# A graph convolution on one core: chunks of 512 places, two a group, become chunks of 256 places, three a group

## The chip, the core and the metric

The kernel runs on one core of a Trainium2 chip. The core has five engines with queues of their own: TensorE (PE, with its weight loads PEld), VectorE (DVE), ScalarE (ACT), GpSimd (POOL) and SyncE (SP, which here only issues DMAs), and 16 DMA engines. They meet through semaphores alone. The metric is the device time of one execution in microseconds (us), the median of several runs.

## The reference

```python
h = x @ W_in                                             # 12500 nodes x 128
Wij = ssp(f_ij[:, 0, :] @ W_f1 + b_f1) @ W_f2 + b_f2     # 212500 edges, 20 -> 128 -> 128
x_ij = h[idx_j] * Wij * f_ij_cutoff                      # idx_j = dst, sorted
agg = segment_sum(x_ij, idx_i, num_segments=n_atoms)     # idx_i = src, in any order
out = ssp(agg @ W_o1 + b_o1) @ W_o2 + b_o2
x = layernorm(x + out)                                   # ssp(v) = softplus(v) - log 2
```

An edge takes the row of `h` at its sorted end, multiplies it by a filter worked out from 20 radial values and a cutoff, and adds the product to the node at its unsorted end.

## The kernel before, in words

Edges go in 416 groups of 512 (four tiles of 128). A section is two groups. Nodes are summed by block of 128: the unsorted end of an edge lies in one of 104 blocks.

*Start.* The kernel writes `h` to DRAM in three bf16 parts, and counts for each region how many edges of each partition fall into each block. The counts give every edge a place (`next_slot`): in the DRAM table `slots` the edges of a block stand together. A region is a run of groups with places of its own; there are three, of 168, 132 and 116 groups (`REGION_ENDS`).

*A group's step.* PE multiplies the radial values by W_f1 (`filter_in`, L618), ACT and DVE make ssp of it (L771, L779, L787, L996), PE multiplies by W_f2 (`filter_out`, L653) and picks the rows of `h` with a one-hot of the sorted ends (`pick_rows`, L641; the one-hot is DVE's L987), ACT scales them by the cutoff (L797), and DVE multiplies both into the message (`msg_step`, L1008) in one of three slots of `ring`. DVE also reads each edge's place (`rank_step`, L1019 and L1022, four tiles a group; `slot_step`, L1031). POOL writes the messages, 132 floats with the node's number behind them, to `slots` by four indirect DMAs (`scatter`, L485).

*A chunk.* When all scatters of a region have landed, its places are read back as chunks of 512 consecutive places of one block. SP reads the first place from the table `first_i` and issues the load (`load_chunk`, L399 to L407) into one of six buffers. DVE makes a one-hot of the node numbers (`hot_step`, L1040: in one instruction over four tiles, number minus the block's first node, compared with a ramp). PE multiplies chunk by one-hot, four tiles into one sum (`add_chunk`, L666), and DVE adds that to the block's columns of `agg_t` in SBUF (`sum_step`, L1071), at a column that it reads from a table into a register (`read_cols`, L1056, twelve at each turn of the loop). The number of chunks is fixed: one for each group plus 100 in each region, for blocks whose last chunk is not full, 716 in all.

*The order.* All engines walk the same list of steps (`over_edges`); UNROLL = 6 steps are one turn of a hardware loop, and the steps around a region's end are written out. Step c holds group c and, from step 169, two chunks. So groups 0 to 167 run without chunks, groups 168 to 415 with those of earlier regions, and steps 416 to 526 hold chunks alone. From step 480 on a batch of 512 nodes joins every second step (`out_first` L682, `out_ssp` L1146, `out_second` L694, `residual` L1157, `rstd_step`, `normalise` L845): the output layers and the layer norm of nodes whose blocks are complete. In a step, SP issues on even steps a section's three loads (radial values L378, ends L383, rows of `h` L392), and then the chunk loads of three steps back.

## Time and profile before

| | |
|---|---|
| median of 3 runs | 2761.88 us (2760.01 to 2765.35) |
| the profiled execution | 2757.57 us, its span 2755.7 us |
| granted PE clock over the span | 0.944 |
| DVE busy | 2342.4 us, 85% |
| PE busy | 2113.9 us, 77% |
| POOL busy | 1705.3 us, 62% |
| ACT busy | 1445.9 us, 52% |
| queue 1 (SP and ACT), share of 16 DMA engines | 43.0% |
| HBM | 303.95 MB read, 130.09 MB written |

The span runs from the first to the last instruction; the execution's own time is 1.9 us longer. Busy times add up the instructions of an engine, and neighbours on DVE overlap in the record: a DVE instruction shows longer than the distance to the next one's start, so that distance is what it takes. The queue of SP is not among the busy engines; its loads show in the timeline. A waiting engine says nothing by itself: what counts is which engine, in each stage, never waits.

### The profile page before, as it was taken

How to read it: one execution, taken by the hardware profiler on the slowest of the kernel's cores; microseconds unless marked ns; L12 is line 12 of the kernel's file. 1: busy time of each engine (PE TensorE's matmuls, PEld its weight loads, DVE VectorE, ACT ScalarE, POOL GpSimd, SP SyncE). 2: the span in 40 equal slices, each digit the busy share in tenths (PEclk: the TensorE clock that was granted, in tenths of full speed). 3: DMA queues.
4: the chain of work that ended last, by engine and by line, in shares of the span. 5: the costliest groups of instructions: out<-in, count | busy, mean ns of one | idle time of the engine just before them, and what ended most of it. 6: DMA issues, size and time to landing. Idle time of an engine off the chain costs nothing.

```text
span 2755.7 us, 73574 instructions
## 1 busy us (share of the span) xinstructions
PE 2113.9 (77%) x16068; PEld 1716.7 (62%) x16068; DVE 2342.4 (85%) x8639; ACT 1445.9 (52%) x3604; POOL 1705.3 (62%) x1720
## 2 busy tenths in 40 slices
PE   4666677666666768888888888888888888777886
PEld 4544455444444557777777777777777777666775
DVE  6687777777777779999999999999999999766886
ACT  1556666666666655555555555555555555000454
POOL 4177777777777767777777777777777777200000
PEclk9788888988888889999999999999999999999998
DMA  4623333332333356666666666666766666677664
GB/s 150 215 86 99 98 96 94 98 98 92 97 98 97 94 149 187 187 190 187 188 188 189 187 188 193 194 187 186 190 188 187 187 189 177 173 191 196 194 199 133
DMA packets 237858, 435.20 MB, mean 158 GB/s; under 512 B 48844, under 2 KB 76436, under 8 KB 237668
## 3 DMA queue, kind: packets, MB, share of 16 engines
q1 hardware_dynamic: 179776, 309.51, 43.0%
q0 software_dynamic: 56256, 120.64, 12.1%
q10 hardware_dynamic: 1739, 4.09, 0.4%
q8 instruction: 31, 0.51, 0.1%
q14 instruction: 56, 0.45, 0.1%
HBM read 303.95 MB, written 130.09 MB: 158 GB/s over the span
## 4 chain that ended last, share of the span: by engine, by line
DVE 34%; issue 28%; POOL 16%; PE 8%; DMA 7%; DVEq 5%; ACT 1%; SPq 0%; POOLq 0%; ACTq 0%
POOL slots L485 16%; DVE rank_all L1019 8%; DVE arena L996 6%; DVE next_slot L1022 5%; DVE agg_t L1071 4%; PE ps L666 3%; DMA arena<-slots 3%; DVE arena L1040 3%; DMA slots<-arena,row_idx 3%; DVE arena L1008 2%; DVE row_idx L1031 1%; PE ps L694 1%; DVE pick_bits L987 1%; DVEq L1040 1%; DVEq L1056 1%
## 5 line engine op out<-in xcount | busy, mean ns | idle before, releaser
L485 POOL DMA_INDIRECT slots<-arena,row_idx x1664 | 1661.9, 999 | 640.6 <-issue 511.2
L666 PE MATMUL ps<-arena 128*128 128x128 f32 x5728 | 779.6, 282 | 274.1 <-DVE agg_t L1071 274.1
L666 PEld LDWEIGHTS ps<-arena 128*128 128x128 f32 x5728 | 689.0, 192 | 343.7 <-DVE arena L1040 264.8
L797 ACT ACTIVATE arena<-ps,cut_sb 128x128 f32<-128x128 f32 x1664 | 475.6, 368 | 407.7 <-PE ps L641 403.3
L1019 DVE SCALAR_TENSOR_TENSOR rank_all<-ramp_sb,hi_f,next_slot 128x104 f32<-128x104 f32 x1664 | 536.8, 323 | 64.0 <-DVE row_idx L1031 30.3
L1040 DVE SCALAR_TENSOR_TENSOR arena<-arena,block_low,ramp_sb 128x512 f32<-128x512 f32 x716 | 535.6, 748 | 57.4 <-DMA arena<-slots 50.0
L1022 DVE SCALAR_TENSOR_TENSOR next_slot<-ramp_sb,hi_f,next_slot 128x104 f32<-128x104 f32 x1664 | 540.1, 325 | 0.2
L653 PEld LDWEIGHTS ps<-w_f_sb,arena 128*128 128x128 f32 x3328 | 475.3, 206 | 53.7 <-issue 14.7
L653 PE MATMUL ps<-w_f_sb,arena 128*128 128x128 f32 x3328 | 475.6, 290 | 0.0
L618 PE MATMUL ps<-rbf_in,w_f_sb 128*128 128x512 f32 x832 | 467.0, 645 | 6.9 <-DMA rbf_in<-rbf_t 6.9
L651 PE MATMUL ps<-bias,ones 128*128 128x512 bf16 x416 | 168.4, 405 | 288.7 <-DVE arena L996 288.7
L651 PEld LDWEIGHTS ps<-bias,ones 128*128 128x128 bf16 x416 | 40.8, 98 | 546.2 <-DVE arena L996 474.0
L641 PE MATMUL ps<-h_win,pick_bits 128*128 128x128 bf16 x4992 | 380.1, 231 | 0.0
L641 PEld LDWEIGHTS ps<-h_win,pick_bits 128*128 128x128 bf16 x4992 | 346.0, 105 | 8.8 <-DMA h_win<-h_parts 1.4
L771 ACT ACTIVATE arena<-ps 128x512 f32<-128x512 f32 x416 | 251.4, 604 | 164.7 <-PE ps L618 164.7
L996 DVE SCALAR_TENSOR_TENSOR arena<-ps,arena 128x512 f32<-128x512 f32 x416 | 286.7, 689 | 43.9 <-ACT arena L787 42.9
L787 ACT ACTIVATE arena<-arena,half_sb 128x512 f32<-128x512 f32 x416 | 300.2, 722 | 13.5
L1008 DVE TENSOR_TENSOR arena<-ps,arena 128x512 f32<-128x512 f32 x416 | 284.8, 685 | 10.6 <-PE ps L653 10.1
L779 ACT ACTIVATE arena<-arena 128x512 f32<-128x512 f32 x416 | 262.3, 630 | 13.3
L808 ACT COPY arena<-src_f 128x4 f32 (+1 forms) x416 | 78.4, 188 | 328.7 <-DMA slots<-arena,row_idx 328.4
L528 POOL DMA_DIRECT2D out<-rbf_in x25 | 13.6, 545 | 372.6 <-ACT rbf_in L845 372.6
L1071 DVE TENSOR_TENSOR agg_t<-agg_t,ps 128x128 f32 x716 | 202.7, 283 | 45.0 <-DVE agg_t L1071 22.9
(109 smaller groups left out, 1121.0 us busy)
## 6 DMA issues: line engine op xcount, KB each, us to landing
arena<-slots SPq DMA_DIRECT2D x716, 264.0 KB
dst_rep_bits<-dst SPq DMA_DIRECT2D x208, 256.0 KB
slots<-arena,row_idx POOLq DMA_INDIRECT x1664
h_win<-h_parts SPq DMA_DIRECT2D x208, 96.0 KB
rbf_in<-rbf_t SPq DMA_DIRECT2D x208, 84.0 KB
h_parts<-agg_t SPq DMA_DIRECT2D x25, 384.0 KB, 3.4
x_in<-x_cols SPq DMA_DIRECT2D x25, 256.0 KB, 4.0
x_in<-x_rows SPq DMA_DIRECT2D x25, 256.0 KB, 3.7
```

The costliest lines, as they stand in the source:

```text
L485: nc.gpsimd.indirect_dma_start(out=slots, out_offset=bass.IndirectOffsetOnAxis(ap=row_idx[:, c % RING, q:q + 1].bitcast(u32), axis=0), in_ ...
L618: nc.tensor.matmul(ps_z[:, c % 2, :], w_f1_sb[:, :], rbf_in[:, section_slot(c), half * GROUP:(half + 1) * GROUP], start=True, stop=True).t ...
L641: last = nc.tensor.matmul(ps_h[:, c % 2, q * FEAT:(q + 1) * FEAT], lhs, rhs, start=(t == 0), stop=(t == PARTS - 1))
L653: last = nc.tensor.matmul(ps_w[:, c % 2, q * FEAT:(q + 1) * FEAT], act1[:, c % 2, q * P:(q + 1) * P], w_f2_sb[:, :], start=False, stop=(q ...
L666: last = nc.tensor.matmul(ps_c[:, turn(c, r, 2), 0:P], chunk[:, turn(c, r, CHUNK_BUFS), t, 0:FEAT], one_hot[:, turn(c, r, ONE_HOTS), t, :] ...
L797: last = nc.scalar.activation(h_cut[:, c % 2, q, :], ps_h[:, c % 2, q * FEAT:(q + 1) * FEAT], ACT.Copy, scale=cut_sb[:, ds(group(i, c) * T ...
L996: nc.vector.scalar_tensor_tensor(out=act1[:, c % 2, :], in0=ps_z[:, c % 2, :], scalar=0.0, in1=yz[:, c % 2, :], op0=ALU.max, op1=ALU.add). ...
L1008: nc.vector.tensor_tensor(ring[:, c % RING, :, 0:FEAT], ps_w[:, c % 2, :].rearrange("p (q f) -> p q f", q=4), h_cut[:, c % 2, :, :], ALU.m ...
L1019: nc.vector.scalar_tensor_tensor(out=rank_all[:, :], in0=ramp_sb[:, 0:BLOCKS], scalar=hi_f[:, ds(tile, 1)], in1=next_slot[:, region(i, c), ...
L1022: nc.vector.scalar_tensor_tensor(out=next_slot[:, region(i, c), :], in0=ramp_sb[:, 0:BLOCKS], scalar=hi_f[:, ds(tile, 1)], in1=next_slot[: ...
L1040: nc.vector.scalar_tensor_tensor(out=one_hot[:, turn(c, r, ONE_HOTS), :, :], in0=chunk[:, slot, :, FEAT].unsqueeze(2).to_broadcast([P, TIL ...
L1071: nc.vector.tensor_tensor(agg_t[:, ds(col, P)], agg_t[:, ds(col, P)], ps_c[:, turn(c, r, 2), 0:P], ALU.add).then_inc(sum_done, 1)
```

## The change

Chunks hold 256 places (`CHUNK_TILES = 2`), and a step holds three of them. There are now two for each group plus 100 in each region, 1132 in all; the regions are 158, 134 and 124 groups. There are 18 chunk buffers and 9 one-hot buffers, of half the size. The one-hot is made tile by tile: one tensor (the ramp) and two scalars per partition, the block's first node and the edge's node number. The loop has 12 steps a turn, and the columns are read in four portions in it. Batches join at steps worked out from the chunk that completes them, three in four steps from step 506. DVE's ssp of a batch writes its result in the order in which the second product reads it. The tables are worked out region by region, and some buffers change places in SBUF.

```diff
-UNROLL = 6
+UNROLL = 12
-REGION_ENDS = (168, 300, GROUPS)
+REGION_ENDS = (158, 292, GROUPS)
+CHUNK_TILES = 2
+CHUNK_SLOTS = CHUNK_TILES * P
-REGION_CHUNKS = [g + OUT_BLOCKS for g in REGION_GROUPS]
+REGION_CHUNKS = [g * (GROUP // CHUNK_SLOTS) + OUT_BLOCKS for g in REGION_GROUPS]
-CHUNKS_PER_GROUP = 2
+CHUNKS_PER_GROUP = 3
-CHUNK_BUFS, ONE_HOTS = 6, 4
+CHUNK_BUFS, ONE_HOTS = 18, 9
-STEPS_PER_BATCH = 4 // CHUNKS_PER_GROUP
-OUT_FROM = FIRST + 3 + (CHUNK_FROM[-1] + REGION_GROUPS[-1] + 3) // CHUNKS_PER_GROUP
-LAST_STEP = OUT_FROM + (BATCHES + 6) * STEPS_PER_BATCH
+WHOLE_FROM = CHUNK_FROM[-1] + REGION_GROUPS[-1] * (GROUP // CHUNK_SLOTS)
+COMPLETE = [min(WHOLE_FROM + 4 * (b + 1), CHUNKS) for b in range(BATCHES)]
+OUT_STEPS = [FIRST + 3 + (n - 1) // CHUNKS_PER_GROUP + max(0, b - BATCHES + 1) for b, n in enumerate(COMPLETE)]
+OUT_FROM, LAST_STEP = OUT_STEPS[0], OUT_STEPS[-1] + 12
...
                 sp.dma_start(chunk[:, slot, :, :].rearrange("p t f -> p (t f)"),
-                             slots[ds(first, GROUP), :].rearrange("(p t) f -> p (t f)", t=TILES_PER_GROUP)).then_inc(
+                             slots[ds(first, CHUNK_SLOTS), :].rearrange("(p t) f -> p (t f)", t=CHUNK_TILES)).then_inc(
                     chunk_loaded[slot], 16)
...
-                for t in range(TILES_PER_GROUP):
+                for t in range(CHUNK_TILES):
                     last = nc.tensor.matmul(ps_c[:, turn(c, r, 2), 0:P], chunk[:, turn(c, r, CHUNK_BUFS), t, 0:FEAT],
                                             one_hot[:, turn(c, r, ONE_HOTS), t, :],
-                                            start=(t == 0), stop=(t == TILES_PER_GROUP - 1))
+                                            start=(t == 0), stop=(t == CHUNK_TILES - 1))
...
-                                            act1[:, slot, :].rearrange("f (p k) -> f k p", k=4)[:, k, :], w_o2_sb[:, :],
+                                            act1[:, slot, k * P:(k + 1) * P], w_o2_sb[:, :],
...
                     add_chunk(i, c, 1)
+                    add_chunk(i, c, 2)
...
-                nc.vector.scalar_tensor_tensor(
-                    out=one_hot[:, turn(c, r, ONE_HOTS), :, :],
-                    in0=chunk[:, slot, :, FEAT].unsqueeze(2).to_broadcast([P, TILES_PER_GROUP, P]),
-                    scalar=block_low[:, ds(k, 1)],
-                    in1=ramp_sb[:, 0:P].unsqueeze(1).to_broadcast([P, TILES_PER_GROUP, P]),
-                    op0=ALU.subtract, op1=ALU.is_equal).then_inc(hot_done, 1)
+                for t in range(CHUNK_TILES):
+                    last = nc.vector.tensor_scalar(one_hot[:, turn(c, r, ONE_HOTS), t, :], ramp_sb[:, 0:P],
+                                                   block_low[:, ds(k, 1)], chunk[:, slot, t, FEAT:FEAT + 1],
+                                                   ALU.add, ALU.is_equal)
+                last.then_inc(hot_done, 1)
...
-            def read_cols(i, c):
-                steps = 1
-                if not isinstance(i, int):
-                    steps = UNROLL if c == -1 else 0
+            def read_cols(i, c, first):
+                if isinstance(i, int):
+                    start, n = (c - 1, 1), 3 if first else 0
+                else:
+                    start, n = (c - first, 0), {0: 12 * first, 11: 0 if first else 1}.get(c, 12 if c % 4 == 3 and not first else 0)
...
-                nc.vector.scalar_tensor_tensor(out=act1[:, slot, :], in0=ps_w[:, slot, :], scalar=0.0,
-                                               in1=yz[:, slot, :], op0=ALU.max, op1=ALU.add).then_inc(ssp2_done, 1)
+                nc.vector.scalar_tensor_tensor(out=act1[:, slot, :].rearrange("f (k p) -> f p k", k=4),
+                                               in0=ps_w[:, slot, :].rearrange("f (p k) -> f p k", k=4), scalar=0.0,
+                                               in1=yz[:, slot, :].rearrange("f (p k) -> f p k", k=4),
+                                               op0=ALU.max, op1=ALU.add).then_inc(ssp2_done, 1)
...
             def edge_step(i, c):
                 rank_step(i, c + 1, 0)
+                read_cols(i, c, 1)
+                sum_step(i, c - 1, 1)
                 hot_step(i, c + 1, 0)
-                read_cols(i, c - 1)
-                sum_step(i, c - 1, 0)
                 rank_step(i, c + 1, 1)
-                sum_step(i, c - 1, 1)
+                sum_step(i, c - 1, 2)
                 pick_step(i, c + 2)
+                read_cols(i, c, 0)
                 msg_step(i, c)
+                sum_step(i, c, 0)
                 rank_step(i, c + 1, 2)
                 hot_step(i, c + 1, 1)
                 ssp_step(i, c + 1)
                 rank_step(i, c + 1, 3)
+                hot_step(i, c + 1, 2)
                 slot_step(i, c + 1)
```

SP, one step of the stage with chunks alone, in the straight code behind the loop. Before (`first_i` is the table of first places, `chunk_mm` the count of finished products):

```order
L399 TENSOR_LOAD first_i
L399 ISA x2
L407 ISA [waits chunk_mm]
L407 DMA arena<-slots 128x528
L399 TENSOR_LOAD first_i
L399 ISA x2
L407 ISA [waits chunk_mm]
L407 DMA arena<-slots 128x528
```

And now, with new line numbers:

```order
L401 TENSOR_LOAD first_i
L401 ISA x2
L409 ISA [waits chunk_mm]
L409 DMA arena<-slots 128x264
L401 TENSOR_LOAD first_i
L401 ISA x2
L409 ISA [waits chunk_mm]
L409 DMA arena<-slots 128x264
L401 TENSOR_LOAD first_i
L401 ISA x2
L409 ISA [waits chunk_mm]
L409 DMA arena<-slots 128x264
```

A step has three loads where it had two; each load still has its own read of the table, its wait and its DMA, and moves 264 floats a partition instead of 528.

DVE, the middle of a step in the loop of the stage with chunks. Before, from a one-hot to the pick:

```order
L1040 ISA [waits chunk_mm,chunk_loaded4]
L1040 SCALAR_TENSOR_TENSOR arena<-arena,block_low,ramp_sb 128x512
L1071 ISA [waits sum_done,chunk_mm]
L1071 TENSOR_TENSOR agg_t<-agg_t,ps 128x128
L1016 REGISTER_ALU
L1019 ISA [waits next_done]
L1019 SCALAR_TENSOR_TENSOR rank_all,slot_f<-ramp_sb,hi_f,next_slot 128x104
L1022 SCALAR_TENSOR_TENSOR next_slot<-ramp_sb,hi_f,next_slot 128x104
L1071 ISA [waits sum_done,chunk_mm]
L1071 TENSOR_TENSOR agg_t<-agg_t,ps 128x128
L987 ISA [waits hg_done,dst_loaded2]
L987 TENSOR_SCALAR pick_bits<-dst_rep_bits,base_lane 128x512
```

And now, from a one-hot to the message, in one of the steps that read columns:

```order
L1035 ISA [waits chunk_mm,chunk_loaded3]
L1035 TENSOR_SCALAR arena<-ramp_sb,block_low,arena 128x128 x2
L1010 REGISTER_ALU
L1013 ISA [waits next_done]
L1013 SCALAR_TENSOR_TENSOR rank_all,slot_f<-ramp_sb,hi_f,next_slot 128x104
L1016 SCALAR_TENSOR_TENSOR next_slot<-ramp_sb,hi_f,next_slot 128x104
L1066 ISA [waits sum_done,chunk_mm]
L1066 TENSOR_TENSOR agg_t<-agg_t,ps 128x128
L981 TENSOR_SCALAR pick_bits<-dst_rep_bits,base_lane 128x512 [waits hg_done]
L1051 REGISTER_ALU
L1051 TENSOR_LOAD sum_col
L1002 TENSOR_TENSOR arena<-ps,arena 128x4x128 [waits landed0,hcut_done,w_done]
```

The one-hot is two instructions of 128 columns instead of one of 512, and one of the four reads of columns of a turn stands between the pick and the message.

## Rows read from the trace of the kernel before

**Rows 1.** By stretch: us, busy of PE, PEld, DVE, ACT, POOL; PE clock, DMA share, GB/s.

```profile
300.00:900.00 600.00, 401.87 (x2697) 285.95 (x2695) 451.32 (x1879) 371.19 (x942) 457.34 (x469) 0.87 0.32 96
1100.00:2300.00 1200.00, 1029.77 (x8512) 859.94 (x8510) 1160.49 (x4368) 697.07 (x1746) 880.85 (x873) 1.00 0.68 188
2366.00:2540.00 174.00, 124.90 (x973) 115.12 (x974) 119.34 (x244) 0.00 (x0) 0.00 (x0) 0.98 0.71 190
2560.00:2720.00 160.00, 134.98 (x864) 118.03 (x862) 138.03 (x453) 76.09 (x176) 9.99 (x19) 1.00 0.69 197
```

**Rows 2.** The same by stretch for the message (L1008) alone.

```profile
1100.00:2300.00 1200.00, 149.49 (x218) 1.00 0.68 188
```

**Rows 3.** L1008 and L682, first and last start; one step of the chain, start and us.

```profile
L1008 DVE TENSOR_TENSOR arena<-ps,arena x416: 671/685/695, 123.0 to 2354.5; 128x512 f32<-128x512 f32 x139
...
L682 PE MATMUL ps<-agg_t,w_o_sb x50: 592/592/593, 2546.3 to 2733.8; 128*128 128x512 f32 x50
...
2363.25 2.67 DMA arena<-slots
```

**Rows 4.** Timeline of SP: start, us from first start to last end, loads.

```profile
995.12 3.62 SPq L407 DMA_DIRECT2D arena<-slots  x4
...
2462.47 2.92 SPq L407 DMA_DIRECT2D arena<-slots  x3
...
2469.51 1.55 SPq L407 DMA_DIRECT2D arena<-slots  x2
...
2680.81 1.45 SPq L407 DMA_DIRECT2D arena<-slots  x2
```

**Rows 5.** Issues of L407 and L392 (min/median/max ns); two groups of ACT (mean ns second).

```profile
L407 SPq DMA_DIRECT2D arena<-slots x716: 332/333/647, 995.1 to 2718.8; - x179
...
L392 SPq DMA_DIRECT2D h_win<-h_parts x208: 332/333/346, 114.9 to 2319.3; - x104
...
L797 ACT ACTIVATE arena<-ps,cut_sb 128x128 f32<-128x128 f32 x1664 | 475.6, 368 | 407.7 <-PE ps L641 403.3 <-issue 3.3
...
L845 ACT ACTIVATE rbf_in<-arena,rstd 128x128 f32<-128x128 f32 x100 | 40.8, 479 | 0.6 <-DVE rstd L1184 0.6
```

**Rows 6.** Waits of SP from 2366 to 2540: us, times, longest.

```profile
SPq L406 <- PE ps L666: 20.5, 42, 1.7
```

**Rows 7.** Timeline of DVE in one group of the stage with chunks.

```profile
1503.15 0.74 DVE L1040 SCALAR_TENSOR_TENSOR arena<-arena,block_low,ramp_sb 128x512 f32<-128x512 f32 x1
1503.82 0.28 DVE L1071 TENSOR_TENSOR agg_t<-agg_t,ps 128x128 f32 x1
1504.01 0.32 DVE L1019 SCALAR_TENSOR_TENSOR rank_all<-ramp_sb,hi_f,next_slot 128x104 f32<-128x104 f32 x1
...
1504.69 0.35 DVE L987 TENSOR_SCALAR pick_bits<-dst_rep_bits,base_lane 128x512 bf16<-128x512 int16 x1
1504.96 0.68 DVE L1008 TENSOR_TENSOR arena<-ps,arena 128x512 f32<-128x512 f32 x1
```

**Rows 8.** Timeline of DVE at a turn of the loop.

```profile
1524.49 0.33 DVE L1019 SCALAR_TENSOR_TENSOR rank_all<-ramp_sb,hi_f,next_slot 128x104 f32<-128x104 f32 x1 [0.51 <-DVE row_idx L1031]
...
1526.09 0.29 DVE L1071 TENSOR_TENSOR agg_t<-agg_t,ps 128x128 f32 x1 [0.37 <-issue]
```

**Rows 9.** Timeline of DVE at the comparison with one scalar per partition.

```profile
137.42 0.85 DVE L1089 TENSOR_SCALAR agg_t<-ramp_sb,block_f 104x268 f32<-104x268 f32 x3
138.19 0.32 DVE L1019 SCALAR_TENSOR_TENSOR rank_all<-ramp_sb,hi_f,next_slot 128x104 f32<-128x104 f32 x1
```

**Rows 10.** Timeline of DVE, the residual of two batches in a row.

```profile
2615.09 0.69 DVE L1157 TENSOR_TENSOR arena<-ps,x_in 128x512 f32<-128x512 f32 x1 [0.42 <-PE ps L694]
...
2623.18 0.69 DVE L1157 TENSOR_TENSOR arena<-ps,x_in 128x512 f32<-128x512 f32 x1 [0.42 <-PE ps L694]
```

**Rows 11.** Timeline of POOL, indirect DMAs beside the pick and beside an old one-hot.

```profile
1503.84 0.96 POOL L485 DMA_INDIRECT slots<-arena,row_idx  x1 [0.30 <-issue]
...
1506.51 1.11 POOL L485 DMA_INDIRECT slots<-arena,row_idx  x1 [0.45 <-issue]
```

128 lines of the change are left out of this document (56 added, 72 removed).

## The prediction, as it was put on record

> **What bounds the kernel now.** I read the busy time by stretch first, then the ends of the stages, then the DVE and SP in order of time. Below, stage A is the groups without chunks, B the groups with chunks, C1 the chunks after the last group, C2 the output batches beside the last chunks.
>
> The stretches [rows 1] show four regimes. In A the POOL is the clock: 469 indirect DMAs in 600 us, 1.28 us each, four to a group, so 5.12 us a group; the DVE idles a quarter of it. In B the DVE is busy 97% [rows 1] and a group takes 1200 / 218 = 5.50 us [rows 2]. In C1 no engine is full: DVE 69%, PE 72%, DMA share 0.71, 122 one-hots in 174 us, 1.43 us a chunk [rows 1]. In C2 the DVE is busy 86% [rows 1], and what it does there is a chain with its own waits; a batch takes 8.09 us [rows 10]. The last group's message is at 2354.5 and the first output product at 2546.3 [rows 3], so C1 lasts 191.8 us and C2 with the drain 209.4.
>
> What fills C1 is found on SP, the queue that issues the chunk loads. Where nothing holds it, four loads in straight code start (3.62 - 0.33) / 3 = 1.10 us apart; in the loop three start (2.92 - 0.33) / 2 = 1.29 apart, and where the loop needs no separate register step 1.22; late in the program, in straight code with a wait in it, 1.12 [rows 4]. Of C1's 174 us SP waits for a free buffer only 20.5 [rows 6]: the other 1.26 us of each 1.43 is SP working. So SP is already 88% full there, with 264 KB a load.
>
> **The change, part by part.**
>
> *Counts.* Chunks go from 716 of 512 places to 1132 of 256. A shrinks from 168 to 158 groups, B grows from 248 to 258. Steps from 416 on hold 363 chunks where they held 222. The first batch may start after chunk 1036, where it was chunk 620.
>
> *Stage A.* Ten groups fewer at 5.12: -51 us. Its bound, the POOL, is not touched.
>
> *Stage B, the DVE.* Starts of neighbours give what an instruction really takes: the old one-hot 0.67 (1503.15 to 1503.82), the sum 0.19, the pick 0.27 (1504.69 to 1504.96) [rows 7]. Before, 5.50 holds 0.15 for the turn of the loop: 0.51 of idle at the turn and 0.37 behind the read of twelve columns, each once in six groups [rows 8]; 5.35 is left. Out go 2 x 0.67 and 2 x 0.19, in come 3 x 0.19: 5.35 - 1.34 + 0.19 = 4.20. The turn comes once in twelve groups (0.04), but there are now four reads in those twelve, three of twelve values and behind shorter instructions; at 0.4 to 0.6 each I take 2.0 us, 0.17 a group. That is 4.41 plus six new one-hots.
>
> The new one-hot (128x128, one tensor in, two scalars per partition) does not occur in the trace. The nearest is the comparison with one such scalar: three of 239 columns on average start 0.257 apart (137.42 to 138.19) [rows 9]. A column of the old one-hot costs at most 0.67 / 512 = 1.3 ns and, by the sum, 0.67 - 0.19 over 384 columns more, at least some 1.2; at that the 239 columns alone would overfill the 0.257, so the comparison goes about twice as fast, near 0.5 to 0.6 ns, and 128 columns with one scalar are 0.257 - 111 x 0.0005 = 0.20. For the second scalar the only witness is ACT, where an activation with two takes 0.479 and one with one 0.368 [rows 5]; part of that 0.11 is the other source memory. Ends: 0.20 (second one free, no stall) and 0.27 (it costs like the first). I take 0.23, which also stands for short stalls of a sequencer that now feeds many short instructions. Six are 1.38, the group 5.79 us, and 258 of them 1494 against 248 x 5.50 = 1364: +130. With 0.20 it is +84, with 0.27 +192.
>
> PE loses 4 of its 8 passes per chunk but gets half as many chunks again; it is busy 86% of B [rows 1] and does not decide. The DMA engines get three quarters of the chunk bytes. SP must issue six loads in two groups, 7.8 us at 1.29, and three section loads; even at 1.29 each these end at 11.7 against the DVE's 11.6, and two of the three skip the table read, so SP just keeps pace. 18 buffers cover what it falls back.
>
> *Stage C1.* This is where the change costs most. A load of 96 KB takes SP the same 333 ns as one of 264 KB [rows 5]: halving a chunk does not halve its issue. Chunk 784, the first of the last region, may be loaded when all scatters have landed, as chunk 500 before, 2363.25 - 2354.5 = 8.8 us after the last message [rows 3]. From there to chunk 1036 are 252 loads. 216 stand in the loop, of which 17 in 36 have the register step (17 x 1.29 + 19 x 1.22 = 45.1 per 36, so 1.25 each, 271 us), 36 in straight code, 1.12 each with their wait (40 us). With 8.8 ahead and some 6 behind for landing, one-hot, product and sum, C1 is 326 us against 191.8: +134. The DVE would need only 2 x 0.23 + 0.19 = 0.65 us a chunk there and PE some 0.5; both wait. That 18 buffers lift the wait for a free one is worth the 20.5 us of [rows 6] at most, and it is in the number, since I use unhindered starts. Ends: all loads at 1.12 (+105) and all at 1.29 plus 10 us for table reads that are held up (+158).
>
> *Stage C2.* Four chunks a batch as before, now 8 x 0.23 = 1.84 instead of 4 x 0.67 = 2.68; and the second product reads its weights in place, so the 0.42 that the residual waits for it [rows 10] goes. 8.09 becomes 6.83; what is late next is the DVE itself, SP needs 4 x 1.12 and one load. 24 batches: -30 us. Ends -10 (strided writes of act1 cost the DVE, and two batches collide in consecutive steps) and -40.
>
> *Table and start.* Three tables by region instead of one, one step more each; the POOL is behind there anyway, and the trace has 600 us of POOL-bound stage after it. Taken as 0, -3 to +5.
>
> *Sum.* The profiled execution took 2757.6 (span 2755.7 and 1.9 around it). 2757.6 - 51 + 130 + 134 - 30 = 2941. The median of the runs shown, 2761.9, lies 4.3 above the profiled one, so 2945.
>
> **A rule against the change.** The POOL works beside the one-hots all through B. In the trace an indirect DMA that begins beside an old one-hot takes 1.11 [rows 11] instead of the mean 457.3 / 469 = 0.98 of A [rows 1], while one beside the pick, at 1503.84, takes its usual 0.96 [rows 11]. The Trainium skill (SBUF — State Buffer, "Who interferes with whom") says that a VectorE instruction that takes two elements at a time, as one from SBUF to SBUF with a single tensor input can, or that has two SBUF inputs, shares a pair of ports with GpSimd, and that the second to come is blocked. The trace agrees for the old one-hot, 1.11, and not for the pick, 0.96.
>
> **The rivals.**
> 1. *The POOL becomes the bound of B.* If each of six one-hots in a group costs it the 0.15 of [rows 11], a group needs 5.12 + 0.90 = 6.02: +189 in B instead of +130, 3004 in all. For it: six collisions where there were two. Against: each is a third as long, and the pick, of the new one-hot's kind, cost the POOL nothing. The rule of the Trainium skill named above would bring this about.
> 2. *Cheap DVE, cheap SP.* 0.20 a one-hot without stalls and all loads at 1.12: 2757.6 - 51 + 84 + 105 - 35 + 4 = 2865.
> 3. *PE slow in C.* In A, with PE 67% busy, the granted clock is 0.87 [rows 1]. In the new C1 PE has about 0.5 us of work in 1.25. If it enters C2 at the lower level of 1.2 GHz and stays, its 8.09 x 0.84 = 6.8 us a batch, less 2.1 for the halved chunks, double to 9.4 instead of the DVE's 6.83: +62, 3007. Against: C2 itself keeps PE busier, and at 0.72 busy C1 had 0.98 [rows 1].
> 4. *Not slower.* SP's start-to-start would have to fall to 0.65 us, the DVE's pace, because part of the 333 ns or of the table read overlaps in a long run of loads. C1 is then 8.8 + 252 x 0.65 + 6 = 179, -13 us, and with B at +84 and C2 at -40 the total is 2742. It decides from about 0.73 us a load down. Against it stand all three starts of [rows 4]; the shortest is 1.10.
>
> The Trainium skill (DMA: Bandwidth & Descriptors, "Latency and other measured facts") gives a read of a register from a table a floor of about 600 ns; by it a load would take SP some 1.5 us and C1 another 70 us. No row here agrees: the whole start-to-start is 1.10 to 1.29.
>
> **How the numbers follow.** Forecast 60%, about 2890 to 2985; rival 2 15%; rival 1 10%; rival 3 8%; rival 4 5%, a small rest anywhere. The range 2840 to 3010 leaves rival 4 and the tails outside. This kernel's times can tell 0.2%, about 5.5 us, from no change. Faster 0.05, within 0.01, slower 0.94.
>
> **What would show it.** C1's chunks 1.2 to 1.3 us apart with SP never waiting for a buffer, and DVE and PE each under 60% busy there; a group of B at 5.6 to 6.0 with the DVE still over 95%; one-hots of 0.2 to 0.27 start to start; a batch of C2 at 6.5 to 7.2. It is wrong if SP starts loads under 0.8 us apart, if DVE idles in B for DMA or POOL, or if C1 lasts under 250 us.

## The result and the profile after

The changed kernel takes 3024.2 us (median of 4 runs, 3022.1 to 3027.7) against 2761.0 us beside it: a ratio of 1.0957, 95% interval 1.0932 to 1.0983. The forecast was 2945 with a range of 2840 to 3010, so the direction was right and the size was not: 79 us are missing, and the time lies 14 us above the range. The profiled execution has a span of 3026.0 us, 270.3 more than before.

By stretch, in the columns of [rows 1]; the stretches of the changed kernel are A, B, C1 and C2.

```profile
300.00:900.00 600.00, 387.18 (x2653) 284.35 (x2691) 444.92 (x1868) 368.15 (x935) 457.54 (x468) 0.86 0.32 97
1100.00:2300.00 1200.00, 951.56 (x6978) 740.62 (x7079) 1143.76 (x5057) 643.92 (x1618) 781.04 (x810) 0.96 0.55 153
2480.00:2800.00 320.00, 225.22 (x968) 188.18 (x968) 196.66 (x727) 0.00 (x0) 0.00 (x0) 0.65 0.37 102
2830.00:2980.00 150.00, 103.94 (x496) 81.52 (x504) 117.60 (x482) 66.97 (x155) 8.21 (x15) 0.79 0.44 128
```

The ends of the stages, as in [rows 3]: the message (L1002) and the first output product (L675), with the first and last start.

```profile
L1002 DVE TENSOR_TENSOR arena<-ps,arena x416: 670/678/693, 121.8 to 2458.3; 128x512 f32<-128x512 f32 x139
L675 PE MATMUL ps<-agg_t,w_o_sb x50: 592/593/1061, 2813.9 to 3000.5; 128*128 128x512 f32 x50
```

With the starts of the message of group 168 before (999.1) and of group 158 after (940.8) the span divides so:

| stage | before | after | difference | forecast |
|---|---|---|---|---|
| A, up to the first group with chunks | 999.1 | 940.8 | -58 | -51 |
| B, to the last message | 1355.4 | 1517.5 | +162 | +130 |
| C1, to the first output product | 191.8 | 355.6 | +164 | +134 |
| C2 and the drain | 209.4 | 212.1 | +3 | -30 |

POOL is as slow in A as before (468 indirect DMAs in 600 us). B, C1 and C2 each cost some 30 us more than was worked out. Where each lies in the trace:

*B.* The DVE is busy 95% and a group takes 5.88 us. In order of time, DVE in a group of B (start, us, operation; compare [rows 7]):

```profile
1501.31 0.32 DVE L1016 SCALAR_TENSOR_TENSOR next_slot<-ramp_sb,hi_f,next_slot 128x104 f32<-128x104 f32 x1
1501.55 0.60 DVE L1035 TENSOR_SCALAR arena<-ramp_sb,block_low,arena 128x128 f32<-128x128 f32 x2
1502.06 0.68 DVE L990 SCALAR_TENSOR_TENSOR arena<-ps,arena 128x512 f32<-128x512 f32 x1
```

Two one-hots occupy 1502.06 - 1501.55 = 0.51 us. And at a turn of the loop, where [rows 8] had 0.51 and 0.37:

```profile
1565.33 0.37 DVE L1025 CAST row_idx<-slot_f 128x4 int32<-128x4 f32 x1
1568.91 0.33 DVE L1013 SCALAR_TENSOR_TENSOR rank_all<-ramp_sb,hi_f,next_slot 128x104 f32<-128x104 f32 x1 [3.21 <-issue]
...
1570.28 0.29 DVE L1066 TENSOR_TENSOR agg_t<-agg_t,ps 128x128 f32 x1 [0.79 <-issue]
```

The engine stands, that is, neither works nor waits for a semaphore, 3.21 us for nothing but its own queue; this is the longest of the 17 turns in B, where it stands 2.3 to 3.2 us, 2.6 in the mean. The DMA queue that brings instructions (packets, MB, share; before, then after) points to what it waited for:

```profile
q14 instruction: 56, 0.45, 0.1%
```

```profile
q14 instruction: 363, 2.97, 0.3%
```

Packets of 8 KB: of these, 11 fell between 1100 and 2300 us before, and 196 after.

One instruction got cheaper that no step of the prediction had looked at. Where the cast of the places stands (before, then after), the next instruction starts 0.22 us behind it before and 0.07 after:

```profile
1502.44 0.17 DVE L1031 CAST row_idx<-slot_f 128x4 int32<-128x4 f32 x1
1502.66 0.33 DVE L1019 SCALAR_TENSOR_TENSOR rank_all<-ramp_sb,hi_f,next_slot 128x104 f32<-128x104 f32 x1
```

```profile
1503.66 0.37 DVE L1025 CAST row_idx<-slot_f 128x4 int32<-128x4 f32 x1
1503.73 0.32 DVE L1013 SCALAR_TENSOR_TENSOR rank_all<-ramp_sb,hi_f,next_slot 128x104 f32<-128x104 f32 x1
```

*C1.* SP's loads in order of time (compare [rows 4]) and all waits of the DVE from 2470 to 2800 us:

```profile
2617.72 21.46 SPq L409 DMA_DIRECT2D arena<-slots  x18
2629.95 20.13 SPq L409 DMA_DIRECT2D arena<-slots  x14
```

```profile
DVE arena L1035 <- DMA arena<-slots: 89.4, 152, 3.2
DVE agg_t L1066 <- PE ps L659: 18.0, 41, 1.2
```

18 loads come (21.46 - 0.33) / 17 = 1.24 us apart. The second row overlaps the first and has a turn of SP's loop in it: 1.52 apart; one gap there is 4.0 us. SP has no wait in the list of waits, the DVE has 152 for loads. Read from all starts, the gap is 1.22 to 1.30 inside the loop and 4.0 at each of its five turns: 1.32 in the mean.

*C2.* A batch takes (3000.5 - 2813.9) / 24 = 7.8 us, in a rhythm of about 13, 5 and 7: three batches in neighbouring steps, then none. DVE's waits in 165 us of C2, after (2825 to 2990) and before (2560 to 2725):

```profile
DVE agg_t L1066 <- PE ps L659: 19.9, 26, 1.9
DVE agg_t L1066 <- issue: 9.3, 17, 0.9
DVE arena L1147 <- DMA x_in<-x_rows: 3.6, 1, 3.6
```

```profile
DVE agg_t L1071 <- DVE agg_t L1071: 8.2, 41, 0.2
DVE arena L1157 <- PE ps L694: 7.6, 19, 0.4
```

### The profile page after: what moved, and what is told of

Same layout as the page of the kernel before. It is cut to its first block, busy times and chain, and to the rows that moved or that the text cites. A ratio compares the mean times of both kernels' runs of the same rounds, so it can differ in the third digit from the quotient of the medians.

```text
span 3026.0 us, 77985 instructions
## 1 busy us (share of the span) xinstructions
PE 2182.4 (72%) x14659; PEld 1694.6 (56%) x14852; DVE 2522.3 (83%) x10604; ACT 1444.0 (48%) x3604; POOL 1659.9 (55%) x1720
## 4 chain that ended last, share of the span: by engine, by line
DVE 33%; issue 30%; POOL 10%; SPq 7%; PE 7%; DVEq 6%; DMA 5%; ACT 1%; POOLq 0%; ACTq 0%
POOL slots L489 10%; DVE rank_all L1013 8%; DVE next_slot L1016 7%; DVE arena L1035 6%; DVE agg_t L1066 4%; SPq L401 4%; DMA slots<-arena,row_idx 4%; SPq L409 3%; PE ps L659 3%; DVE arena L1002 2%; DVE arena L990 2%; DVEq L1051 1%; DVEq L1066 1%; DVEq L1035 1%; DVE row_idx L1025 1%
## 5 line engine op out<-in xcount | busy, mean ns | idle before, releaser
L489 POOL DMA_INDIRECT slots<-arena,row_idx x1664 | 1616.6, 972 | 791.2 <-issue 439.5
L659 PE MATMUL ps<-arena 128*128 128x128 f32 x4528 | 854.1, 325 | 452.3 <-DVE agg_t L1066 446.7
L1035 DVE TENSOR_SCALAR arena<-ramp_sb,block_low,arena 128x128 f32<-128x128 f32 x2264 | 671.3, 339 | 105.9 <-DMA arena<-slots 103.2
L1013 DVE SCALAR_TENSOR_TENSOR rank_all<-ramp_sb,hi_f,next_slot 128x104 f32<-128x104 f32 x1664 | 526.5, 316 | 105.2 <-issue 82.9
L1016 DVE SCALAR_TENSOR_TENSOR next_slot<-ramp_sb,hi_f,next_slot 128x104 f32<-128x104 f32 x1664 | 530.3, 319 | 1.1
L765 ACT ACTIVATE arena<-ps 128x512 f32<-128x512 f32 x416 | 251.1, 604 | 331.2 <-PE ps L611 331.1
L634 PE MATMUL ps<-h_win,pick_bits 128*128 128x128 bf16 x4992 | 391.9, 235 | 0.0
L1066 DVE TENSOR_TENSOR agg_t<-agg_t,ps 128x128 f32 x1132 | 313.8, 277 | 91.4 <-PE ps L659 41.3
L634 PEld LDWEIGHTS ps<-h_win,pick_bits 128*128 128x128 bf16 x4992 | 357.8, 107 | 9.5 <-DMA h_win<-h_parts 1.3
L1002 DVE TENSOR_TENSOR arena<-ps,arena 128x512 f32<-128x512 f32 x416 | 282.6, 679 | 3.1 <-PE ps L646 2.8
L810 ACT ACTIVATE arena<-ps 128x512 f32<-128x512 f32 x25 | 14.9, 596 | 459.2 <-PE ps L675 459.0
```

The source lines that it names most:

```text
L489: nc.gpsimd.indirect_dma_start(out=slots, out_offset=bass.IndirectOffsetOnAxis(ap=row_idx[:, c % RING, q:q + 1].bitcast(u32), axis=0), in_ ...
L634: last = nc.tensor.matmul(ps_h[:, c % 2, q * FEAT:(q + 1) * FEAT], lhs, rhs, start=(t == 0), stop=(t == PARTS - 1))
L659: last = nc.tensor.matmul(ps_c[:, turn(c, r, 2), 0:P], chunk[:, turn(c, r, CHUNK_BUFS), t, 0:FEAT], one_hot[:, turn(c, r, ONE_HOTS), t, :] ...
L1002: nc.vector.tensor_tensor(ring[:, c % RING, :, 0:FEAT], ps_w[:, c % 2, :].rearrange("p (q f) -> p q f", q=4), h_cut[:, c % 2, :, :], ALU.m ...
L1013: nc.vector.scalar_tensor_tensor(out=rank_all[:, :], in0=ramp_sb[:, 0:BLOCKS], scalar=hi_f[:, ds(tile, 1)], in1=next_slot[:, region(i, c), ...
L1016: nc.vector.scalar_tensor_tensor(out=next_slot[:, region(i, c), :], in0=ramp_sb[:, 0:BLOCKS], scalar=hi_f[:, ds(tile, 1)], in1=next_slot[: ...
```

## The experiments

Times are medians; "ratio" is to the kernel before on the same chip, with its 95% interval.

### Who paces C1: SP's loads

```diff
-                first = sp.value_load(first_i[0:1, ds(k, 1)], ...)       # ahead of every load
+                    _, read = nc.values_load_multi_w_load_instructions(  # once a step, for its loads
+                        first_i[0:1, ds(chunk_of(i, c, 0), len(ks))], engines=[mybir.EngineType.SP], ...)
```

> The changed kernel, but SP reads the first rows of a step's three chunks with one read of three registers instead of one read before each load. Theory S (the 252 loads of C1 are paced by SP alone): the two reads saved are worth some 0.4 to 0.6 us each with their register work, a load then costs SP about 0.7 to 0.9, and what is late next is PE, whose two products of a chunk took 230 / 250 = 0.92 us at the granted clock of 0.66. C1 falls from 356 us to about 252 x 0.95 + 15 = 255, the whole to 2910 to 2935. Rival R (C1 is paced by the round trip DVE, PE, DVE over two PSUM buffers at the low clock, and SP only seems to be): C1 stays within 10 us of 356, the whole within 0.3% of 3024. Stage B: under both unchanged, or some us less.

Measured: 2916.4 us, ratio 1.056 [1.054, 1.058]. C1 is 252.6 us (from the last message to the first write of act1, the ssp of the first batch; 359.5 in the changed kernel) where theory S had 255. B is 5 us longer, and C2, from the first to the last write of act1, 181.6 us instead of 189.7: about half of these 8 us lie between the first batches, which come late in the changed kernel. SP in the loop, and the stretch:

```profile
2590.05 14.94 SPq L420 DMA_DIRECT2D arena<-slots  x17
2490.00:2690.00 200.00, 147.59 (x880) 120.44 (x880) 166.47 (x659) 0.00 (x0) 0.00 (x0) 0.96 0.54 149
```

(14.94 - 0.33) / 16 = 0.91 us a load, where it was 1.32 in the mean, and SP still has no wait. So what SP does for a load paces C1: shown. The edit takes away more than reads, though. SP's instructions of the read in C1 (count: min/median/max ns), in the changed kernel and then in this one:

```profile
L401 SPq FUSED_REGOPS  x451: 51/152/159, 2480.2 to 2799.6; - x151
L401 SPq TENSOR_LOAD <-first_i x241: 263/267/278, 2479.9 to 2799.3; - x121
L401 SPq SEQ_ASSERT  x241: 18/18/24, 2480.4 to 2799.8; - x121
```

```profile
L402 SPq TENSOR_LOAD <-first_i x74: 663/668/687, 2489.5 to 2689.4; - x74
L402 SPq FUSED_REGOPS  x66: 51/51/51, 2497.1 to 2689.3; - x66
```

The new read skips the check of the value's bounds, which stood behind every old one: the register instruction of 0.15 us and the assertion (the `L401 ISA x2` of the listing), start to start 0.26 us together. That is 0.26 x 252 = 67 of the 107 us. Another 12 are the turns of SP's loop: with 199 instructions a turn instead of 307 it stands 0.24 us at each of five turns and not 2.6. Some 28 us are left for the reads themselves, 0.67 us for three values instead of 3 x 0.27 and their address. No run takes these three apart; the shares are read from the traces. PE's clock rose from 0.65 to 0.96 by itself as the chunks came faster; that PE at the lower level would be next did not come.

### What a one-hot costs, and what it does to its neighbours

```diff
-                for t in range(CHUNK_TILES):
-                    last = nc.vector.tensor_scalar(one_hot[:, ..., t, :], ramp_sb[:, 0:P], block_low[:, ds(k, 1)],
-                                                   chunk[:, slot, t, FEAT:FEAT + 1], ALU.add, ALU.is_equal)
+                nc.vector.scalar_tensor_tensor(out=one_hot[...], in0=chunk[...], scalar=block_low[:, ds(k, 1)],
+                                               in1=ramp_sb[...], op0=ALU.subtract, op1=ALU.is_equal)  # 256 columns
```

> The changed kernel, but the two one-hots of a chunk are made by one instruction of the old form over 256 columns instead of two with two scalars. Theory F (a short instruction on DVE carries a fixed cost that the split pays twice): the new ones start 0.256 us apart, 0.51 a chunk; the old form over 512 columns was 0.67 and over 256 should be about 0.35. B falls by 3 x 0.16 x 258 = 125 us, from 5.90 to about 5.42 us a group, C1 stays (SP), C2 falls by up to 4 x 0.16 x 24 = 15: the whole 2885 to 2905. Rival: B is held at its pace by SP's six loads and three section loads in two groups, so that a shorter DVE only waits more: the whole stays above 2980.

Measured: 2976.6 us, ratio 1.078 [1.076, 1.080]: B -45, C2 -8. The two groups of the DVE from 1100 to 2300 us that changed (busy, mean ns), here and in the changed kernel:

```profile
L1034 DVE SCALAR_TENSOR_TENSOR arena<-arena,block_low,ramp_sb 128x256 f32<-128x256 f32 x625 | 296.7, 475 | 0.6
L981 DVE TENSOR_SCALAR pick_bits<-dst_rep_bits,base_lane 128x512 bf16<-128x512 int16 x209 | 104.9, 502 | 0.0
```

```profile
L1035 DVE TENSOR_SCALAR arena<-ramp_sb,block_low,arena 128x128 f32<-128x128 f32 x1215 | 360.6, 337 | 0.7
L981 DVE TENSOR_SCALAR pick_bits<-dst_rep_bits,base_lane 128x512 bf16<-128x512 int16 x202 | 69.5, 344 | 0.2
```

The one form starts 0.396 us ahead of its neighbour and the two forms 0.512: 0.35 us a group, not 0.48. Half of that comes back in the pick, 0.16 us longer. Sorted by what stands beside it, the pick takes 0.51 in the mean beside an indirect DMA of POOL and 0.35 without one; in the changed kernel 0.34 either way. What counts is the point of the indirect DMA at which the pick begins: 153 of the 209 picks here begin 0.45 to 0.65 us into one, and nearly all of these take 0.56; so do 8 of the 218 in the kernel before, and all others of both take 0.39 or less. In the changed kernel none begins there, most within 0.1 us of the start of one. There it is the cast that begins 0.55 to 0.6 us into one and shows 0.37 instead of 0.16, at no cost, since its neighbour starts 0.07 us behind it all the same.

The other way round, in the kernel before:

```diff
-                nc.vector.scalar_tensor_tensor(...)                  # one of 512 columns
+                for t in range(TILES_PER_GROUP): ... tensor_scalar   # four of 128, as in the change
```

> The kernel before with only the one-hots changed: four instructions of 128 columns with two scalars a chunk instead of one of 512. Theory F (each new one takes 0.256 us start to start on DVE, whatever stands around it): 4 x 0.256 = 1.02 against 0.66, 0.36 a chunk. B rises by 2 x 0.36 x 248 = 178 us, C1 by under 10 (it is not paced by the DVE), C2 by up to 4 x 0.36 x 24 = 35: the whole 2950 to 2980. Rival (as in the run with one instruction a chunk, about half of what the form costs is given back by its neighbours, the pick above all): B rises by about 90, the whole about 2870.

Measured: 3043.1 us, ratio 1.100 [1.098, 1.102], 63 to 93 us above theory F: B +249 instead of +178. The one-hots took what they should (0.256 each). The rest led to the next set: the DVE stood 3.2 us behind the branch at each turn of one of the two loops of B, with 299 instructions a turn instead of 263.

### What a turn of a loop costs

```diff
-UNROLL = 12
+UNROLL = 6
```

> The changed kernel with six groups in a turn of its loops instead of twelve (DVE reads its columns nine at a time, twice a turn). Theory T (a body twice as long makes the turn itself dear: in B the DVE stands about 2.8 us at each turn of twelve groups, where it stood 0.5 at a turn of six before; SP loses about 2.8 us at each turn of 36 loads): with the old length the turn costs about 0.5 to 0.9 for six groups, B falls by 258 x (0.23 - 0.10) = 34 us, C1 by 5 to 10, the whole to about 2980 to 2988. Rival (the stand is a price for each turn, whatever the length): twice as many turns, B rises by 258 x 0.23 = 60 and C1 by 20, the whole 3100. Rival (the stand is absorbed elsewhere): within 0.3% of 3024.

Measured: 3203.4 us, ratio 1.160 [1.158, 1.162]: every theory missed. Two things came together. The shorter body still has 322 instructions on DVE (634 in the changed kernel) and stands 2.3 to 3.5 us at each turn, 2.9 in the mean, now twice as often. And DVE reads its columns nine at a time here, which is dearer than twelve (reads of the column table: min/median/max ns; changed kernel, then this one):

```profile
L1051 DVEq TENSOR_LOAD <-sum_col x170: 310/846/1429, 943.6 to 2992.7; - x170
```

```profile
L1051 DVEq TENSOR_LOAD <-sum_col x162: 598/1728/2305, 942.5 to 3167.5; - x162
DVE agg_t L1066 <- issue: 87.5, 59, 2.2
DVE rank_all L1013 <- issue: 78.4, 27, 3.5
```

The kernel before with a loop of twelve and nothing else:

```diff
-UNROLL = 6
+UNROLL = 12
```

> The kernel before with twelve groups in a turn of its loops instead of six and nothing else (DVE still reads its columns for six groups at a time). Theory I: both DVE's body (about 526) and SP's (about 306) are too long: DVE stands 3.5 us at each of 20 turns in B, 70, and the 0.9 of 41 short turns goes, -36: B +34, C1 up to +10, the whole 2795 to 2810. Rival (only the number of turns counts): B -18, the whole about 2745.

Measured: 2801.3 us, ratio 1.016 [1.015, 1.018], as theory I had it: 223 instruction packets where there were 56, the DVE stands 3.5 us at each turn, B +41, C1 unchanged. Doubling the body alone makes the kernel slower.

The kernel before with tiny instructions at the end of each group, in DVE's loops alone (three, and six in a second kernel):

```diff
+                    for w in range(3):
+                        nc.vector.memset(spare[:, w:w + 1], 0.0)
```

> The kernel before with three tiny instructions (a memset of 128x1) at the end of each group of DVE's loops: a turn has about 281 instructions in the trace instead of 263. Each should start within 0.06 to 0.1 us of the next, so B rises by 248 x 3 x 0.08 = 60 us, the whole to about 2815. Theory I (length of the body, turning point between 285 and 299): the time behind the branch stays at 0.3 us and the instruction queue moves no more than before between 1100 and 2300 us (11 packets).

> The same with six of them a group: about 299 a turn, as in the run with the one-hots made tile by tile. Theory I: besides 248 x 6 x 0.08 = 120 us in B the DVE stands about 3 us at each of some 38 turns, +95: the whole 2950 to 2980, and packets of the instruction queue all through B. Rival (the kind of work, not the length): only the 120, the whole 2870 to 2885, about twice the rise of the run with three, and no packets. Rival of both (a finer rule than the count, where the body lies in memory for instance): the stand shows already with 281, or not at all with 299.

Measured: 2856.6 us with 281 instructions a turn (ratio 1.036 [1.033, 1.038]) and 2855.6 with 299 (1.035 [1.033, 1.037]). Three memsets make a group 0.03 us longer (5.53 below against 5.50), 7 us in 248 groups; the rest of the 98 us is something else. Messages in 630 us in the first and in the second loop of B (busy, count; clock, DMA share, GB/s), first with 281, then with 299:

```profile
1070.00:1700.00 630.00, 78.00 (x114) 1.00 0.68 187
1800.00:2430.00 630.00, 68.27 (x100) 0.91 0.58 163
```

```profile
1070.00:1700.00 630.00, 69.14 (x101) 0.93 0.60 167
1800.00:2430.00 630.00, 77.67 (x114) 1.00 0.67 186
```

With 281 the first loop runs free (630 / 114 = 5.53 us a group) and the second stands 4.2 us behind each branch (6.30); with 299 it is the other way round (3.4 us, 6.24 against 5.53). The queue that brings instructions says the same; with 281, in the first and in the second stretch:

```profile
q14 instruction: 1, 0.01, 0.0%
q14 instruction: 83, 0.68, 0.4%
```

With 299 it is 82 packets and then 9. So a stand is a fetch of instructions: packets and stands come and go together. The work of the two loops is the same, so both theories fall in part: the length alone does not decide, and neither does the kind of work. SP shows it too: with 300 instructions a turn it stood 2.6 to 4.0 us in both loops of B in e1, and in neither (0.2 us) in e11, the kernel before with a loop of twelve. What is left is where a body of this length comes to lie among the instructions, which shifts with every instruction added ahead of it. The Trainium skill (Runtime: NRT & Kernel Launch, "Instruction fetch mechanics") says that instructions come in blocks of 256, that an engine holds two of them (PE eight), and that a taken branch to a block it does not hold waits for the fetch. The runs agree: on the DVE 263 a turn never stood, 281 and 299 stood in one loop of two, 520 and 634 in both, and PE with 955 a turn in the changed kernel not at all. By that rule a body of more than 256 and at most 512 fits or not by where its first block begins; the place itself was not measured, so this last step is argued and not shown. Empty instructions in place of the memsets told nothing: a turn in the trace still has 263 instructions, so whether they reached the engine is not known.

> The kernel before, with three empty instructions at the end of each group of DVE's loops: a turn of six groups grows from 263 to about 281 instructions in the trace. Theory I (instructions have to be fetched again at a turn once the body is too long; the instruction queue moved 11 packets between 1100 and 2300 us in the kernel before, 196 in the changed one, and DVE stood 0.3 us behind the branch with 263 instructions a turn and about 3 with 299 and 322): no stand at 281, the whole within 10 us of 2761. Rival (the time behind a turn comes from the kind of work, short instructions or waits, not from the length of the body): the same, within 10 us.

> The same with six empty instructions a group: about 299 a turn, as many as in the run with the one-hots made tile by tile. Theory I: DVE stands about 3 us at each turn, some 38 turns in B, so B rises by 38 x (3.0 - 0.5) = 95 us and packets of the instruction queue appear all through B; A and C1 hide it; the whole 2845 to 2870. Rival (the kind of work): B rises by no more than the empty instructions take, under 10 us, the whole within 15 us of 2761.

Measured: 2757.2 us with three a group, ratio 1.000 [0.999, 1.001], and 2759.2 with six, ratio 1.001 [1.000, 1.002].

### What paces C1 of the kernel before

The edit of e1 in the kernel before, with two starts a step:

> The kernel before, but SP reads the first rows of a step's two chunks with one read of two registers. Theory S (C1 of the kernel before is paced by SP's 1.26 us a load): a load falls to about 0.9 to 1.0, what is late next is DMA, whose share of 0.71 at 1.43 us a chunk means 1.02 a chunk at full share, so C1 falls from 192 to about 122 x 1.05 + 15 = 143, less in C2 as nothing waits there for SP: the whole about 2710 to 2725. Rival (DMA or the waits for a free buffer pace C1, and SP only fills the time): the whole stays within 0.3% of 2761.

Measured: 2755.1 us, ratio 0.998 [0.997, 0.999]; C1 falls 4 us, not 49. SP now waits for what it had no time to wait for; from 2366 to 2540 us, against the 20.5 of [rows 6]:

```profile
SPq L417 <- PE ps L678: 61.0, 121, 2.8
```

So SP's 88% in the prediction was true and still not the bound alone: behind it, nearly level, stood six buffers over the 8.3 us from the issue of a load to its product. Twelve buffers, in a larger arena (`CHUNK_BUFS` 12 instead of 6, the gathered rows moved into the idle `x_in`):

> The kernel before with 12 chunk buffers instead of 6 and one read a load as it was. After the run in which two starts were read at once and C1 stayed at 190 us: theory L (C1 of before is paced by six buffers over the 8.3 us from the issue of a load to its product, 8.3 / 6 = 1.39 a chunk): with 12 buffers SP is next, at 1.26 a load, C1 falls to 122 x 1.26 + 17 = 171, the whole to about 2740. Rival D (C1 is paced by what the DMA engines move, 188 to 190 GB/s in B and in C1 alike; more loads in flight only wait longer): C1 stays at 190, and the time from issue to sum grows from 9.2 us towards 18; the whole within 0.3% of 2761.

And twelve buffers with one read of two starts:

> Both at once: 12 chunk buffers and one read of two starts a step. Theory L: neither buffers nor SP hold C1, the next is the DMA at its full share, 1.43 x 0.71 = 1.02 us a chunk, or the DVE at 0.86: C1 about 122 x 1.05 + 17 = 145, the whole 2712 to 2720. Rival D (190 GB/s is all that chunk loads get): C1 190, the whole as the kernel before within 0.3%.

Measured: 2748.9 us (ratio 0.996 [0.994, 0.997]) and, with both, 2739.4 us (0.992 [0.990, 0.994]), 0.8% faster than the kernel before. C1 is 182 and 174 us (195 before, measured to the first write of act1): theory L in sign, with half of its size. With both, from 2366 to 2510 us:

```profile
2366.00:2510.00 144.00, 117.19 (x918) 107.87 (x917) 110.50 (x229) 0.00 (x0) 0.00 (x0) 0.99 0.77 223
SPq L415 <- PE ps L676: 34.1, 97, 0.9
```

223 GB/s refutes a ceiling of 190. PE is busy 81%, SP waits for it, from issue to sum a chunk takes 15.6 us, and the DVE waits 16.7 us in this stretch for one of its four one-hot buffers: PE with its two PSUM buffers, or the one-hot buffers, are next. That was read, not tried.

The kernel of e7 with DVE's read of twelve columns at a turn split into two and ten:

```diff
+                if not isinstance(i, int) and c == 0:
+                    read_cols(i, c, UNROLL - 1)
```

> The kernel before with 12 chunk buffers, one read of two starts a step (as e7, 2739), and the read of DVE's columns at a turn split: two at the turn, ten behind the pick of the first group, where the DVE has work queued. In the kernel before the read of twelve takes 1.07 us of DVE's time at each turn, 0.18 a group; if the read of two takes 0.4 and the other one hides, B falls by 41 x 0.6 = 25 us, the whole to about 2715. Rival (the two more instructions a turn lengthen the body from 263 to about 265 and shift all that follows; one of the two loops of B then has to be fetched anew, 3.4 us more at each of its 18 to 20 turns): the whole 2775. Rival (the read of ten is as dear as before, only elsewhere): 2739.

Measured: 2854.3 us, ratio 1.034 [1.032, 1.035]: outside all three. The loops turn free (0.23 us), and the read of ten takes 2.4 us where the read of twelve took 0.9 (the long ones of each row; kernel before, then this one):

```profile
L1056 DVEq TENSOR_LOAD <-sum_col x118: 522/554/970, 1007.1 to 2731.2; - x118
```

```profile
L1065 DVEq TENSOR_LOAD <-sum_col x166: 522/542/2567, 1009.4 to 2829.0; - x166
DVE arena L1018 <- ACT arena L807: 75.6, 32, 2.5
```

The DVE's idle time is put down to ACT by its last semaphore; it is as long as the read that stands just ahead of L1018, so the engine was most likely standing behind its own read.

### What holds C2

> The changed kernel with the old layout of act1: DVE writes it straight (about 0.69 us instead of the 1.03 of the trace after), the second product reads its weights in strides. Theory W (C2 missed its forecast by 33 us through the strided write): 25 x 0.34 is all the DVE can give, less what the second product takes more: the whole 5 to 9 us less. Rival (the write stands in a chain of waits of each batch and counts double): 15 to 25 us less. Rival (C2 is paced by PE and by batches in neighbouring steps): no difference within 3 us.

The edit writes act1 straight and reads it in strides, as before. Measured: 3026.1 us, ratio 1.097 [1.095, 1.098]; C2 -1 us. The strided write costs the DVE 1.03 us instead of 0.69, and undoing it gives nothing, as the last rival had it.

```diff
+                if not exists(i, c):                      # behind the last group
+                    for w in range(2):
+                        nc.tensor.matmul(ps_z[:, w, :], bias3[:, 1, 0:FEAT], ones16[:, :], start=True, stop=True)
                 pe.wait_ge(hot_done, k + 1)
```

> The changed kernel; behind the last group PE makes two idle products of 512 columns in bf16 before each product of a chunk, into banks that nothing reads any more. Theory K (C2 missed its 6.83 us a batch because PE, at a granted clock of 0.66 in C1 and 0.79 in C2, answers late: the DVE waits 29 us for it in 165 us of C2): the clock rises to 0.95 or more in both, C1 stays at 356 us (SP), C2 falls by 15 to 25 us, the whole 3000 to 3010. Rival (C2 is paced by the order of the batches, three in neighbouring steps and then none, and by two PSUM buffers): the clock rises, and C2 changes by less than 5 us or grows by what the idle products hold up.

```profile
2480.00:2800.00 320.00, 255.55 (x1419) 168.10 (x1444) 196.62 (x724) 0.00 (x0) 0.00 (x0) 0.96 0.38 102
2830.00:2980.00 150.00, 119.05 (x633) 88.16 (x646) 115.45 (x473) 67.23 (x156) 8.20 (x15) 0.90 0.43 126
```

Measured: 3027.7 us, ratio 1.099 [1.097, 1.101]. The clock rose from 0.65 to 0.96 and from 0.79 to 0.90, and C1 and C2 moved by 1 us. For C1 this shows that the clock costs nothing. For C2 it does not separate the clock from the idle products, which take PE's time too.

The changed kernel with another order of DVE's sums behind the last group:

```diff
+                if not late:
                     sum_step(i, c, 0)
                 rank_step(i, c + 1, 2)
...
                 hot_step(i, c + 1, 2)
+                if late:
+                    sum_step(i, c, 0)
+                    read_cols(i, c + 1, 1)
```

> The changed kernel; in the straight steps behind the last group DVE takes a step's first sum after that step's one-hots instead of before the second of them, and reads the columns of the next step's sums at the end of a step instead of at its start. Theory O (in C2 each step has a round trip to PE, 0.8 us before the sum of its first chunk, and 0.4 to 0.9 us behind the read of three columns, because the change put both there): some 33 steps lose 1.2 us each, C2 falls by 25 to 35 us to about 160, the whole 2990 to 3000; B and C1 unchanged. Rival (the batches in three neighbouring steps and none in the fourth set the pace through ACT and the products): C2 falls by less than 8.

In that run the columns of the sums in C1's loop were not read anew, so these sums went to other columns. The same with them read:

> As e15, with the columns of C1's loop read where the changed kernel reads them. e15 had C2 at 181.7 us against 189.7 and the rest unchanged. If that stands, the in-step round trip and the read were worth 8 us of the 33 that C2 missed, the whole 3015 to 3020; theory O as first written (25 to 35 us) has fallen either way.

Measured: 3016.6 us, ratio 1.093 [1.092, 1.095] (e15: 3017.7); C2, from the first to the last write of act1, is 181.6 us against 189.7. Theory O has the sign and a third of the size.

Last, the edits of e1 and e2 together in the changed kernel:

> The changed kernel with one read of three starts a step and one instruction of the old form for the two one-hots of a chunk. If the two parts lie in different stages they add: B 1473 us as in e2, C1 253 as in e1 (SP still), C2 175 to 181: the whole 3024 - 108 - 48 = 2868 less up to 6. If C1 is by now paced by the DVE's round trip it gains more, to 2850. Either way it stays slower than the kernel before, since three loads, three sums and three one-hots a group cost the DVE 1.79 us where two of the old cost 1.72, and the turns of the long loops stay.

Measured: 2862.8 us, ratio 1.038 [1.036, 1.040]; B 1475, C1 252, C2 175. Alone the two gave 108 and 48 us, together 161. Both are needed to come within 4% of the kernel before.

## Why the prediction was wrong, point by point

Three terms of the sum were too small by some 30 us each. The paths of B (the DVE) and C1 (SP) were right, that of C2 was not; and one price stands in two of the terms, the turn of a doubled loop, 35 us in B and 14 in C1.

**A, right.** -51 forecast, -58 measured; a group takes 5.12 us as before. 5 of the 7 us were won ahead of group 148, at the start, which the prediction had put at 0 (-3 to +5): a small term, and outside its own bounds.

**B, direction right, two terms mis-sized.** The first step that failed is "I take 0.23": the new one-hot takes 0.256 start to start, near the end of 0.27. Six of them in 258 groups: 0.026 x 6 x 258 = 40 us. The second is "The turn comes once in twelve groups (0.04)": the DVE stands 2.6 us at a turn, 45 us in the stage where 10 were forecast. [rows 8] had 0.51 for a body of 263 instructions, which stays in the engine; the doubled one of 634 does not. Against these 75 us stand 51 in the other direction. The reads of columns, put at 44, cost 19 and hide the rest. The other instructions of a group, put at 4.20, take 4.10, 26 us less, for which the cast above is enough (0.12 us a group in the mean). The 24 us that remain are the distance from 1494 to 1517.5; the other 9 of the 32 lie in the kernel before, whose stage takes 1355.4 us and not 248 x 5.50 = 1364. That the terms of a group came so near 5.79 (5.88) is in part luck.

**C1, mechanism right, turn left out.** That SP's issue paces it, with the DVE and PE waiting, is shown by e1. The unhindered gaps of [rows 4] held within 0.02 us. What the term lacked: the five turns of SP's loop at 2.8 us above a normal gap (14 us) and three shorter stands a body (about 7); and "some 6 behind" was about 14, since the last load of chunk 1035 is issued at 2799 and the product starts at 2813.9. 14 + 7 + 8 = 29 of the 30. The sign "DVE and PE each under 60% busy" failed: the DVE 61%, PE 70% at a granted clock of 0.65.

**C2, wrong.** 8.09 to 6.83 us a batch was forecast. From the first to the last output product it is 7.8, as before. The start was already off: 8.09 is one batch, and [rows 3] gives (2733.8 - 2546.3) / 24 = 7.81 in the mean, so 7 of the 33 us that are missing were never there. Three parts are sized: the one-hots at 0.256 (8 x 0.026 x 24 = 5 us), the order of sums and reads (8 us, e17) and SP's loads (8 us, e1). If they add, which no run tried for all of them, some 5 us stay open. The error was to subtract busy time from a stage that the prediction itself had called a chain with waits: the 0.42 that the residual waited went, but the DVE's waits as a whole rose from about 17 to 33 us in 165. Neither the strided write (e3) nor, as far as e12 tells, the clock is behind it. The rhythm of three batches in a row and a pause was not changed.

**The rivals.** Rival 1 fell: POOL's indirect DMAs in B take 781.04 / 810 = 0.96 us, not 1.11. The rule of the Trainium skill named there (SBUF, "Who interferes with whom") did not show at the new one-hot, whose neighbour starts 0.256 us behind it at any point of POOL's round; for the pick it did, in e2, where the pick begun 0.45 to 0.65 us into an indirect DMA takes 0.56 us instead of 0.35. Rival 2 fell by the one-hot and by SP's gaps, 1.32 in the mean and not 1.12. Rival 3 had its condition half right (PE's granted clock was 0.65 in C1 but 0.79 in C2) and not its price. Rival 4's 0.65 us a load never came up with one read a load; with one read for three it was 0.91, still above the 0.73 at which it decides.

## What to carry to other kernels

Before unrolling further, count the instructions of each engine's loop body and look at the instruction queue of the profile: packets that come with every turn, and an engine that stands about 3 us for its own queue, mean that the body no longer stays in the engine. Where many small loads are issued by one queue, what the queue does for each is its price whatever its size (1.22 to 1.30 us in a loop here, for 132 KB as for 264 KB): read several registers at once, and look at the check behind each read, the larger part of the gain here. Where two limits stand nearly level (here SP at 88% and six buffers), lifting one gives little (4 and 13 us alone, 21 together), so list the second limit and its price before promising the first.

## What the runs showed of the hardware that was not expected

- A body of 281 or 299 instructions stood in one of two equal loops and not in the other, so 18 tiny instructions cost 98 us and 36 cost 97.
- A read of registers from a table is not proportional to their number: SP 0.27 us for one, 0.48 for two, 0.68 for three; DVE 0.53 for two, 0.85 for twelve, but 2.1 for nine and 2.4 for ten (medians of the reads of each size).
- The check behind one register read took SP 0.26 us, as long as the read itself (0.27).
- The same instruction beside the same indirect DMA is slowed or not by the point at which it begins: the pick took 0.56 us begun 0.45 to 0.65 us into one, and 0.35 begun elsewhere.
- PE's granted clock was 0.65 with PE busy 70% in C1 and rose to 0.96 when the chunks came at 0.9 us (e1) or with idle products (e12); in C1 neither level changed the time, since SP set it.
